# A fused attention and expert block on one core: where the normalised tokens of the second layer norm lie, and when their features are read

### Which function is being tuned?

```python
def _L0_xattn_ref(tgt, memory, ...):
    q = tgt @ in_proj_w[:D].T + in_proj_b[:D]           # k, v alike
    attn = jax.nn.softmax(scores, axis=-1)
    sa = jnp.einsum('bts,bsd->btd', attn, v) @ out_proj_w.T + out_proj_b
    x = _ln(tgt + sa, g1, be1)
    q1 = x @ wq.T + bq
    k2 = memory @ wk.T + bk
    v2 = memory @ wv.T + bv
    cscores = jnp.einsum('btd,bmd->btm', q1, k2) / jnp.sqrt(jnp.float32(DKQ))
    ca = jnp.einsum('btm,bmd->btd', jax.nn.softmax(cscores, axis=-1), v2)
    x = _ln(x + ca, g2, be2)                            # the second normalisation
    ff = jax.nn.relu(x @ w1.T + b1) @ w2.T + b2
    return _ln(x + ff, g3, be3)

x = x + _L0_xattn_ref(_layernorm(x, axis=-1), ctx_1024, ...)
x = x + _L0_ffn_ref(_layernorm(x, axis=-1), Wg, w1, w2)  # gated experts, all with the same w1, w2
```

### What does the change do?

xn moves from region X to region R3: half 0 to its first 8 KiB and half 1 to the second. SP loads the residual into R3 behind the last transposes of xn (`to_feat` 24) rather than behind `c_attT`. ACT and DVE wait in stage 2 for the transposes of their own chunk. TensorE does group 2 of (U_CV, 1) whole ahead of `to_features(2, 0)`. DVE's order is written anew: XS of chunk 2 stands ahead of the affine, and each of the two affine chunks of DVE just ahead of the two XL that need it, in both halves.

```diff
@@ -170,7 +170,7 @@
-        xn = [sb("xn%d" % h, "X", 2 * HS * h, [T, HB, D]) for h in range(2)]
+        xn = [sb("xn%d" % h, "R3", HB * D * 4 * h, [T, HB, D]) for h in range(2)]
@@ -556,7 +556,7 @@
             sp.wait_ge(block_sum, 4)
-            sp.wait_ge(c_attT, B)
+            sp.wait_ge(to_feat, 24)
             sp.dma_start(tok[0:TA, :, :], x[:, 0:TA].rearrange("b t d -> t b d")).then_inc(xres_loaded, 16)
@@ -1076,10 +1076,8 @@
             to_tokens(2, 0, U_CV, XS)
-            unit(U_CV, 1, [0, 1])
-            unit(U_CV, 1, [2], range(KC - 1))
+            unit(U_CV, 1, [0, 1, 2])
             to_features(2, 0, xn[0])
-            unit(U_CV, 1, [2], [KC - 1])
             unit(U_CV, 1, [3])
@@ -1237,7 +1235,7 @@
-                    act.wait_ge(to_feat, 8 * i + KC * h + (KC if i == 2 else k + 1))
+                    act.wait_ge(to_feat, 8 * i + KC * h + k + 1)
@@ -1650,7 +1648,7 @@
-                    dve.wait_ge(to_feat, 8 * i + KC * h + (KC if i == 2 else k + 1))
+                    dve.wait_ge(to_feat, 8 * i + KC * h + k + 1)
@@ -1927,10 +1925,12 @@
             normalise(2, 0, xn[0])
-            unit(U_CV, 1, [1])
-            affine_features(2, 0)
-            norm_features(2, 0)
-            unit(U_CV, 1, [2, 3])
+            unit(U_CV, 1, [1, 2])
+            affine_features(2, 0, [1])
+            norm_features(2, 0, [0, 1])
+            affine_features(2, 0, [3])
+            norm_features(2, 0, [2, 3])
+            unit(U_CV, 1, [3])
             unit(U_F, 0, [0])
@@ -1938,9 +1938,10 @@
             unit(U_F + 1, 0, [0, 1])
-            affine_features(2, 1)
+            affine_features(2, 1, [1])
             norm_features(2, 1, [0, 1])
             unit(U_F + 1, 0, [2])
+            affine_features(2, 1, [3])
             norm_features(2, 1, [2, 3])
```

### What does the profiler show before the change?

One profiled execution on the slowest core, in us unless ns is written; L12 is line 12 of the kernel. 1 busy time (PEld: TensorE's weight loads), 2 busy tenths in 40 slices (PEclk: granted clock), 3 DMA queues, 4 the chain that ended last, 5 costly groups with the idle time before them and its releaser, 6 DMA issues.

```text
span 517.7 us, 7623 instructions
## 1 busy us (share of the span) xinstructions
PE 507.8 (98%) x2970; PEld 486.7 (94%) x2970; DVE 364.7 (70%) x633; ACT 236.5 (46%) x416; POOL 136.5 (26%) x102
## 2 busy tenths in 40 slices
PE   7999999999999999999999999999999999999997
PEld 6899999889988888989999999999999899999996
DVE  3843769796799985886499776378594387596645
ACT  3853652475688975254644333206615534152210
POOL 2530540104032135055404000805541440210000
PEclk9999999999999999999999999999999999999999
DMA  8941212031689861224421232002220022202004
GB/s 243 346 177 58 64 77 81 1 116 57 230 285 332 304 217 35 81 75 97 98 77 68 93 151 82 1 1 82 81 82 1 1 82 81 82 0 82 2 0 128
DMA packets 18444, 53.76 MB, mean 104 GB/s; under 512 B 1640, under 2 KB 2440, under 8 KB 15848
## 3 DMA queue, kind: packets, MB, share of 16 engines
q1 hardware_dynamic: 18348, 53.20, 31.1%
q10 hardware_dynamic: 60, 0.07, 0.1%
HBM read 51.63 MB, written 1.64 MB: 103 GB/s over the span
## 4 chain that ended last, share of the span: by engine, by line
PE 89%; DVE 4%; DMA 3%; ACT 2%; issue 1%; SPq 0%; POOL 0%; DVEq 0%; ACTq 0%
PE ps L736 18%; PE ps L738 18%; PE ps L737 18%; PE ps L782 4%; PE ps L781 4%; PE ps L780 4%; PE ps L836 2%; PE ps L810 2%; PE ps L978 2%; PE ps L980 2%; PE ps L979 2%; DMA tok<-x_in 2%; PE ps L952 2%; PE ps L954 2%; PE ps L953 2%; DMA cnR<-ctxn_in 1%
## 5 line engine op out<-in xcount | busy, mean ns | idle before, releaser
L736 PE MATMUL ps<-AH,WH 128*128 128x400 f32 x284 | 98.9, 348 | 1.3 <-DVE AL L1496 1.1
L738 PE MATMUL ps<-AH,WL 128*128 128x400 f32 x284 | 98.0, 345 | 0.0
L737 PE MATMUL ps<-AL,WH 128*128 128x400 f32 x284 | 97.9, 345 | 0.0
L736 PE MATMUL ps<-XH,WH 128*128 128x400 f32 x224 | 78.0, 348 | 0.1
L738 PE MATMUL ps<-XH,WL 128*128 128x400 f32 x224 | 77.3, 345 | 0.0
L737 PE MATMUL ps<-XL,WH 128*128 128x400 f32 x224 | 77.2, 345 | 0.0
L601 POOL TENSOR_TENSOR WL<-WR,WH 128x512 fp32r<-128x512 f32 x34 | 48.4, 1452 | 73.9 <-ACT WH L1142 73.9
L736 PEld LDWEIGHTS ps<-AH,WH 128*128 128x128 f32 x284 | 53.3, 188 | 3.0 <-DVE AL L1496 2.6
L737 PEld LDWEIGHTS ps<-AL,WH 128*128 128x128 f32 x284 | 53.4, 188 | 0.0
L738 PEld LDWEIGHTS ps<-AH,WL 128*128 128x128 f32 x284 | 53.4, 188 | 0.0
L1142 ACT ACTIVATE WH<-WR 128x512 fp32r<-128x512 f32 x64 | 36.3, 624 | 20.6 <-DMA WR<-wts_in 20.6
(11 more groups left out here) (243 smaller groups left out, 1134.3 us busy)
## 6 DMA issues: line engine op xcount, KB each, us to landing
WR<-wts_in SPq DMA_DIRECT2D x19, 1024.0 KB, 4.8
ctR<-ctxt_in SPq DMA_DIRECT2D x16, 722.0 KB, 5.9
cnR<-ctxn_in SPq DMA_DIRECT2D x16, 512.0 KB, 5.2
cnR<-ctxn_in SPq DMA_DIRECT2D x8, 256.0 KB
tok<-x_in SPq DMA_DIRECT2D x4, 384.0 KB, 10.1
tok<-x_in SPq DMA_DIRECT2D x1, 1536.0 KB
cnR<-ctxn_in SPq DMA_DIRECT2D x8, 160.0 KB
VR<-wvo_in SPq DMA_DIRECT2D x4, 256.0 KB, 6.8
```

Of the source, the lines that this page charges most:

```text
L736: pe.matmul(dst, wh, half(mh, h, k), start=(k == 0), stop=False)
L737: pe.matmul(dst, wh, half(ml, h, k), start=False, stop=False)
L738: mm = pe.matmul(dst, wl, half(mh, h, k), start=False, stop=(k == KC - 1))
```

### How fast was the old version?

| | us |
|---|---|
| median of 3 runs | 519.07 |
| lowest and highest run | 518.35, 520.5 |
| the profiled execution, its own time | 519.52 |
| its span, first to last instruction | 517.7 |
| TensorE matmul busy | 507.8 |
| VectorE (DVE) busy | 364.7 |
| ScalarE (ACT) busy | 236.5 |
| GpSimd (POOL) busy | 136.5 |

### What did the forecast say?

TensorE, busy 98% of the span, was taken as the bound, so only its standstills could be won back: -1.23 + 0.20 - 0.37 = -1.40 us, from 519.07 to 517.7 us, range 516.4 to 519.6.

### What happened to the run time?

The edit hardly moved the run time (-0.38%).

| | median, us | runs | ratio to before, 95% interval |
|---|---|---|---|
| before | 519.07 (518.35 to 520.5) | 7 | |
| with the change | 517.17 (516.95 to 517.6) | 7 | 0.9962 (0.995 to 0.9975) |

The kernel before was run four times more than for its first table; its median and its extremes stayed. The change takes 1.90 us off its median, 0.37%. The interval of the ratio, a gain of 1.3 to 2.6 us, leaves out 1, so the gain is told from no change, a little more finely than the 0.5% that the prediction thought possible. The forecast was 517.7, a gain of 1.4, in a range of 516.4 to 519.6, with 0.91 for a change that can't be told from none.

What follows compares the result with a forecast made beforehand.

Steps and rivals of the forecast that it cites:

- The stop at to_tokens(2, 1): Turning of U_CV's second half: TensorE's stall for XS chunk 3 was to vanish, -1.23 us.
- The new wait for XL: In (U_F, 0) TensorE was to wait up to 0.2 us for the last chunk's XL; +0.20 us taken.
- The prediction's signs: Right: weight-load gap of 0.1 to 0.2 at the last XL; wrong: TensorE waiting for XS or XL, or time outside range.
- AL chunk 3: In (U_F + 1, 0), AL was to run ahead of POOL's L627, the stop shrinking from 0.82 to 0.45: -0.37 us.
- No time by itself: Moving xn to R3, with ACT and DVE starting on a chunk after its 4 transposes, was to gain nothing alone.
- DVE is late because it works off a chain: Stall's cause: DVE waits for 16 transposes, does two affine chunks and four XL, only then XS of chunks 2 and 3.
- Zero for half 1 and for SP: Tokens (2, 1) are covered by 24 matmuls, and tok's load still waits for POOL's block_sum; neither changes the time.
- the stall stays: Rival, chance 0.18: L1511 of XS chunk 3 meets POOL's second operation; gain between 0 and 0.4, 518.8 us.
- The gain is swallowed later: Rival, chance 0.07: TensorE comes 1 us earlier to a stage whose operands come on their own clock; 519.1 us.
- The slower case: Rival, chance 0.08: XS chunk 2 holds up the XL chain; 519.0, or 520.3 us behind a second POOL operation.
- more than forecast: Rival, chance 0.07: the AL stop goes entirely (0.82) and XL costs nothing; -2.05, 517.0 us.

Runs made afterwards that it cites:

- e1: The changed kernel run once more without any edit; 517.30 us, ratio to the kernel before 0.9966.
- e6: The changed kernel with DVE's order in half 1 as before, both affine chunks ahead of the XL; 517.61 us, ratio 0.9975.
- e11: The changed kernel plus a wait on POOL: splits of U_F + 1 only behind XS chunk 3 of (U_CV, 1); 517.69 us, ratio 0.9968.
- e5: The kernel before plus a wait on POOL: block sums of U_F + 2 only after group 0 of (U_F + 1, 0); 518.67 us, ratio 0.9995.
- e10: The kernel before with xn in R3, but old orders around half 0 and waits for all four chunks; 519.17 us, ratio 1.0000.
- e3: The changed kernel with TensorE's and DVE's order around half 0 as before; xn in R3 and waits by chunk stay; 517.67 us, ratio 0.9972.
- e2: The kernel before with only the new order around half 0; xn stays in X, all four chunks waited for; 518.29 us, ratio 0.9984.
- e8: The kernel before plus a wait on POOL: splits of U_F + 1 only behind XS chunk 3 of (U_CV, 1); 517.37 us, ratio 0.9974.
- e4: The changed kernel with XS of chunk 2 behind the XL again on DVE; 518.41 us, ratio 0.9997.

### Why was the prediction right, and where it was not?

**Forecast 517.7, measured 517.17, in the range and of the right sign.** In the trace the sum comes out closely: -1.40 forecast, -1.45 in S2 (-1.20 + 0.07 - 0.32). The three terms are each off by 0.13 or less, and in part against each other. The remaining 0.45 of the 1.90 between the medians has no place in the rows. The traces of all kernels scatter by 1.5 us in the start of the stretch, and the intervals reach down to 1.3 and 1.1 us of gain; the three further kernels with the S1 and S2 of the change (e1, e6, e11) gain 1.72, 1.32 and 1.49 against the kernel before of their own runs. I count it as scatter, which is argued and not shown.

**The stop at to_tokens(2, 1): -1.23.** Right in size: the turning fell from 3.02 to 1.82 us. The point at which it could have failed was judged well, too: the last XS was expected 0.15 us ahead of its need, and came 0.20 ahead. One reading on the way was a little off: by the earlier trace rows the old L1511 ended 0.43 behind the end of POOL's operation (224.81 against 224.38), not 0.48.

**The new wait for XL: +0.20.** Its place was right, its size too large. The chain from stage 1 put the end of the last XL at 223.35; on the clock of before it is 222.14 + 1.19 = 223.33. But the weight load stood back by 0.14, and the matmuls by 0.07. The prediction's signs contradict each other here: a gap of 0.1 to 0.2 was to show it right and a wait for XL wrong. The gap came, as forecast, and it is too short to stand in the list of waits.

**AL chunk 3: -0.37.** Measured -0.32 between the ends of S1 and S2, and the stop went from 0.82 to 0.48. e5 shows the cause by itself: with nothing but POOL's sums moved, AL takes 0.58 and the stop is 0.48. The term hung on less than was thought: L627 was to come no earlier, and on the clock of before it came at 233.83 instead of 234.01, only 0.13 us behind the start of AL.

**"No time by itself" for the place and the waits for it: right for the place (e10), wrong for the waits.** This step gave the whole gain to the order, XS chunk 2 ahead of the affine. The runs give 1.19 us in S1 to the waits by chunk without the order (e3), 0.48 to the order without them (e2), and 1.13 to both. The rows for it were at hand: ACT could start a microsecond earlier, and then the old order has time enough. The sum was right in spite of that, since either way ends at the same stop, and this part of it is luck; the new order of half 0 is worth nothing on top, it even costs 0.06.

**"DVE is late because it works off a chain": half of the cause.** The chain is why DVE comes to the two XS while POOL splits, and POOL makes each of them longer. Without POOL's splits and with the chain as it was, 0.93 us of 1.23 go (e8); with the chain a microsecond earlier and POOL's program as it was, all of it goes (e3). It takes both to make the stop, and either can be mended. The prediction read the 1.08 and 0.99 rightly as waits for POOL and then used them only for what comes after, not to ask what the stop would be without them.

**Zero for half 1 and for SP.** The rest behind S2 is the same with half 1 as before (e6, 282.1 us); tok's load is still released by POOL's last sum.

**The rivals.** Of "the stall stays" there is nothing in the changed kernel; in e4, which differs from it by one unit's place, it is nearly whole (S1 15.15). "The gain is swallowed later" is refuted by the rest behind S2, 281.8 to 282.2 us in all kernels; it is 282.1 to 282.2 with the whole change and 281.9 to 282.0 for the kernel before, so at most 0.3 us is taken back. The slower case didn't occur, and of "more than forecast" neither part did: the stop for AL is still 0.48, and XL costs 0.07.

### What carries over to other kernels?

When an engine's late result stops TensorE, look at the length of its instructions as well as their order: here an instruction of 1.08 us whose like takes 0.58 was the sign that another engine was in its way, and one wait on that other engine, where it has time, can be worth as much as a rearrangement. Price the parts of a change each against the same stop, since two edits that each remove it don't add up. And where a whole program scatters by 1 us, compare stretches between two fixed instructions: here S1 and S2 repeat to 0.01 us and tell gains of 0.3 us from nothing.

### What was not expected of the hardware?

How regular the meetings of DVE and POOL are. In the traces of the kernel before (twice), e5 and e10, XS of chunk 2 takes 1.07 or 1.08 and XS of chunk 3 0.98 or 0.99 us, in the earlier trace rows ending 0.43 us behind the end of a POOL operation, both times. DVE gets in between two POOL operations that stand back to back, and it is then POOL's turn to wait: its operations of 1.30 us become 1.62. The Trainium skill (SBUF — State Buffer, section "Who interferes with whom") has the rule that the later instruction waits for the whole of the earlier one; the traces agree in both directions (the 0.43 us left behind POOL are even a little less than the 0.58 of a free XS; 1.08 against 0.58 us for DVE, 1.62 against 1.30 for POOL), and e8 and e5 show DVE's side by moving only POOL: XS takes 0.57, AL 0.58.
